# Joined gate and up products, and experts split in place with four through DRAM, in a Mamba block with a mixture of experts

**Profiler page.** One profiled execution on the slowest core, in us unless ns is written; L12 is line 12 of the kernel. 1 busy time (PEld: TensorE's weight loads), 2 busy tenths in 40 slices (PEclk: granted clock), 3 DMA queues, 4 the chain that ended last, 5 costly groups with the idle time before them and its releaser, 6 DMA issues.

```text
span 760.8 us, 13878 instructions
## 1 busy us (share of the span) xinstructions
PE 649.2 (85%) x4078; PEld 574.3 (75%) x4079; DVE 435.6 (57%) x818; ACT 327.8 (43%) x657; POOL 236.4 (31%) x263
## 2 busy tenths in 40 slices
PE   3869989989989686989999988899999999999930
PEld 3658768868877575778888877888888888988830
DVE  6766888897877488775656564333333333333325
ACT  3744764864763252334445452333333333333311
POOL 2033254253154213367501051223322232223114
PEclk9979999999999689899999999999999999999985
DMA  5200000000000074453767737416143244311036
GB/s 210 104 1 1 8 16 8 8 14 7 7 15 15 21 260 159 204 209 117 289 250 276 300 133 294 173 41 248 34 146 137 86 199 161 119 41 41 21 114 238
DMA packets 25693, 89.89 MB, mean 118 GB/s; under 512 B 4480, under 2 KB 14720, under 8 KB 23488
## 3 DMA queue, kind: packets, MB, share of 16 engines
q1 hardware_dynamic: 20896, 79.28, 27.2%
q0 software_dynamic: 4768, 10.25, 4.3%
HBM read 56.58 MB, written 32.94 MB: 118 GB/s over the span
## 4 chain that ended last, share of the span: by engine, by line
PE 73%; DVE 11%; issue 6%; ACT 5%; DMA 3%; SPq 0%; DVEq 0%; POOL 0%; ACTq 0%
PE bank L1322 19%; PE bank L1324 17%; PE bank L1323 17%; PE bank L1440 3%; PE bank L1650 3%; PE bank L1431 2%; PE bank L1415 2%; DMA chosen_y<-ry,slot_rows 2%; PE bank L1423 1%; DVE res L1315 1%; DVE hl L1069 1%; ACT xc L582 1%; DVE gate L1067 1%; PE bank L1449 1%; PE bank L1382 1%
## 5 line engine op out<-in xcount | busy, mean ns | idle before, releaser
L1322 PE MATMUL bank<-ring,xsh 128*128 x312 | 103.7, 332 | 25.0 <-issue 25.0
L1324 PE MATMUL bank<-ring,xsl 128*128 x312 | 96.7, 310 | 0.0
L1323 PE MATMUL bank<-ring,xsh 128*128 x312 | 96.3, 309 | 0.0
L1283 DVE TENSOR_TENSOR rh<-rg,bank 128x384 f32<-128x384 f32 x78 | 38.0, 488 | 93.2 <-PE bank L1324 93.2
L512 POOL DMA_INDIRECT pair<-xn_d,slot_token x39 | 37.6, 963 | 170.5 <-PE bank L1622 129.2
L1322 PEld LDWEIGHTS bank<-ring,xsh 128*128 128x128 f32 x312 | 59.2, 190 | 34.0 <-issue 34.0
L1274 DVE TENSOR_TENSOR rhl<-bank,rhh 128x384 fp32r<-128x384 f32 x78 | 38.2, 491 | 80.8 <-ACT rhh L777 80.8
L1322 PE MATMUL bank<-x2h,ring 128*128 (+1 forms) x160 | 64.6, 404 | 7.6 <-DVE gate L1067 5.9
L1323 PE MATMUL bank<-x2l,ring 128*128 (+1 forms) x160 | 64.0, 400 | 0.0
L1324 PE MATMUL bank<-x2h,ring 128*128 (+1 forms) x160 | 63.3, 396 | 0.0
L717 ACT ACTIVATE hh<-gate 128x512 fp32r<-128x512 f32 x40 | 25.3, 632 | 88.1 <-DVE gate L1067 88.1
(11 more groups left out here) (248 smaller groups left out, 1752.3 us busy)
## 6 DMA issues: line engine op xcount, KB each, us to landing
split_d<-ring SPq DMA_DIRECT2D x24, 960.0 KB, 4.1
ring<-split_d SPq DMA_DIRECT2D x6, 3840.0 KB
staging<-experts_dram SPq DMA_DIRECT2D x10, 1920.0 KB, 8.3
picked<-chosen_y SPq DMA_DIRECT2D x16, 256.0 KB, 5.7
xn_d<-xn SPq DMA_DIRECT2D x16, 128.0 KB, 1.7
out_dram<-res SPq DMA_DIRECT2D x8, 256.0 KB, 4.1
res<-u_dram SPq DMA_DIRECT2D x1, 1536.0 KB, 9.7
w_in_s<-w_in_dram SPq DMA_DIRECT2D x1, 1288.0 KB, 6.6
```

What stands on the lines that cost most here:

```text
L1283: dve.tensor_tensor(rh[:, off:off + w], rg[:, off:off + w], bank[2 * half + 1][:, 0:w], ALU.mult).then_inc(rh_ready, 1)
L1322: pe.matmul(out, ah, bh, start=start, stop=False)
L1323: pe.matmul(out, ah, bl, start=False, stop=False)
L1324: return pe.matmul(out, al, bh, start=False, stop=stop)
```

**Starting point.**

| what | value |
|---|---|
| time, median of 3 runs | 762.65 us |
| the profiled execution: its time, its span | 762.71 us, 760.8 us |
| TensorE matmuls | 649.2 us busy (85%), 4078 instructions |
| VectorE | 435.6 us (57%) |
| ScalarE | 327.8 us (43%) |
| GpSimd | 236.4 us (31%) |
| moved by DMA | HBM read 56.58 MB, written 32.94 MB |
| the chain that ended last | TensorE 73%, VectorE 11%, issue 6%, ScalarE 5%, DMA 3% |

**Task.**

```python
x = x + mamba2_mixer(layernorm(x))            # x: 4 x 512 tokens, 256 features
xt = layernorm(x).reshape(2048, 256)
scores = sigmoid(xt @ w_router.T)             # 8 experts
topk_w, topk_i = top_k(scores, 2);  topk_w = topk_w / sum(topk_w)
expert_e(t) = (silu(t @ wg[e].T) * (t @ wu[e].T)) @ wd[e].T      # 256 -> 640 -> 256
x = x + sum over the two chosen experts of topk_w * expert_e(xt)
      + sum over two shared experts of (silu(xt @ sg.T) * (xt @ su.T)) @ sd.T
```

**Modification.** The gate and up columns of 256 (256, 128) hidden features are now the moving data of one matmul of 512 (512, 256) columns into one PSUM bank, in three parts of a slot instead of two times two. All five transposes of a slot stand together, after the down products of the slot before. TensorE reads a place register once a slot and keeps it for the down products; it no longer waits for the loaded expert against a register, VectorE does, before it subtracts for that slot. A routed expert's raw weights are loaded into the low half of a place; ScalarE writes the rounded copy to the high half, VectorE subtracts in place. Experts 4 to 7 are saved to DRAM and loaded again later; experts 1, 0 and 2 stay in places 1, 2 and 0, and expert 3 is loaded when the shared stage is done and split in the first routed slots. GpSimd splits nothing.

```diff
-HALVES = ((0, 3 * P), (3 * P, 2 * P))
+THIRDS = ((0, 2 * P), (2 * P, 2 * P), (4 * P, P))
+PARTS = len(THIRDS)
...
-        ORDER = (2, 3, 4, 5, 6, 7, 0, 1)
-        STORED = NE - 2
-        STAGE_OF = (1, 0, 0, 1, 0, 1, 0, 1)
-        LOW_BY_POOL = (0, 1, 6)
+        ORDER = (4, 5, 6, 7, 1, 0, 2, 3)
+        PAIR = (2, 0, 2, 0, 1, 2, 0, 3)
+        STORED = 4
+        SPLITS = (((0,), (), (1,), ()), ((2, 3), (4,), (5, 6), (7,)), ((8, 9), (10,), (11, 12), (13,)),
+                  ((14, 15), (16,), (17, 18), (19,)), ((20, 21), (22,), (23, 24), (25,)), ((26,), (27,), (), ()))
 
         def part(j, i):
 
             at = slice(i * PART, (i + 1) * PART)
-            home = ring[:, place_of(ORDER[j]) if j >= STORED else place_of(0)]
-            return stage[STAGE_OF[j]][:, at], home[:, 0, at], home[:, 1, at]
+            return whole[PAIR[j]][:, at], ring[:, PAIR[j], 0, at], ring[:, PAIR[j], 1, at]
...
+            sp_.dma_start(stage[1][:], experts_d[NE + 1]).then_inc(stage_loaded[1], 16)
+            load_whole(0)
             sp_.wait_ge(numbers_ready, 5)
             sp_.dma_start(slot_row.rearrange("(p s) o -> p (s o)", p=P), no_row[:]).then_inc(rows_filled, 16)
...
+            sp_.wait_ge(wl_ready, NSH * PIECES)
+            load_whole(1)
+            save(0, 0, 4)
+            save(1, 0, 2)
+            saved(0)
+            load_whole(2)
+            save(1, 2, 4)
+            saved(1)
+            load_whole(3)
+            sp_.wait_ge(down_step, CH * IT)
+            load_whole(4)
+            sp_.wait_ge(rows_sent, 16 * TOPK * TILES)
+            sp_.dma_start(rows_f[:], slot_row.rearrange("(p s) o -> p (s o)", p=P)).then_inc(ring_loaded, 16)
+            save(2, 0, 4)
+            save(3, 0, 2)
+            saved(2)
+            load_whole(5)
+            save(3, 2, 4)
+            saved(3)
+            load_whole(6)
+            sp_.wait_ge(down_step, NSH * CH * IT)
+            load_whole(7)
...
-            for i in range(4):
-                sp_.wait_ge(part_saved[i], 16 * STORED)
-            for j in range(STORED, NE):
-                low, count = low_count(j)
-                sp_.wait_ge(low, count + 4)
-            load_split(2)
-            sp_.wait_ge(down_step, NSH * CH * IT)
-            load_split(3)
...
-            part_low(0)
-            part_low(1)
             pool.wait_ge(slots_ready, 1)
...
-            part_low(6)
...
+            routed_tile(1, True, (28, 29))
+            routed_tile(2, True, (30, 31))
+            with act.Fori(3, SLOTS - 1) as n:
...
+            def expert_loaded(n):
+
+                dve.wait_ge(ring_loaded, dve.value_load(need_i[0:1, bass.ds(n, 1)], min_val=16, max_val=16 * (NE - 1)))
...
             def routed_tile(n, more):
 
-                turned(n, 0)
+                turned(n)
                 gated_tile(n + 1, 0)
-                turned(n, 1)
                 gated_tile(n + 1, 1)
+                gated_tile(n + 1, 2)
                 if more:
+                    expert_loaded(n + 2)
                     turned_in(n + 2)
...
+            def tile_gate_up(n, third, place):
+
+                off, w = THIRDS[third]
+                if third == 0:
+                    pe.wait_ge(xsl_ready, n + 1)
+                for k in range(KT):
+                    last = three(bank[third][:, 0:2 * w], xsh[:, k, :], xsl[:, k, :], gate_up_weights(place, 0, k, off, w),
+                                 gate_up_weights(place, 1, k, off, w), k == 0, k == KT - 1)
+                last.then_inc(rg_ps, 1)
+
+            def tile_turn(n):
+
+                pe.wait_ge(rh_ready, PARTS * n + PARTS)
+                for i in range(IT):
+                    last = pe.transpose(bank[4 + i // 4][:, i % 4 * P:(i % 4 + 1) * P], rh[:, i * P:(i + 1) * P], ident[:])
                 last.then_inc(rht_ps, 1)
...
-            def routed_tile(n, side, more):
-                here = place_loaded(n)
+            def routed_tile(n, side, more, here, before_it):
+
                 tile_gate_up(n, 0, here)
-                tile_turn(n - 1, 1)
                 tile_gate_up(n, 1, here)
+                tile_gate_up(n, 2, here)
                 if more:
                     turn_in(n + 1, 1 - side)
-                tile_down(n - 1, place_at(n - 1))
-                tile_turn(n, 0)
-
-            routed_tile(1, 1, True)
+                tile_down(n - 1, before_it)
+                tile_turn(n)
+
+            routed_tile(1, 1, True, place_at(1), here)
             with pe.Fori(1, (SLOTS - 1) // 2) as m:
-                for side in range(2):
-                    routed_tile(2 * m + side, side, True)
...
+                before_it, here = place_at(2 * m - 1), place_at(2 * m)
+                routed_tile(2 * m, 0, True, here, before_it)
+                routed_tile(2 * m + 1, 1, True, place_at(2 * m + 1), here)
```

More of the change, by code:

```diff
@@ L151, in program @@
         ffn = ExitStack()
-        staging = ffn.enter_context(nc.sbuf_tensor("staging", [P, 2, WEXP], F32))
+        ahead_of, whole = [], []
+        for i in range(PLACES):
+            ahead_of.append(ffn.enter_context(nc.sbuf_tensor(f"ahead_of{i}", [P, WEXP], F32)))
+            whole.append(ffn.enter_context(nc.sbuf_tensor(f"whole{i}", [P, WEXP], F32)))
         ffn.close()
@@ L163, in program @@
         place_of = lambda e: (10 - e) % PLACES
-        stage = [staging[:, i, :] for i in range(2)]
+        stage = [ahead_of[0], whole[0]]
         wh, wl = ([ring[:, 2 * i + 1, j, :] for i in range(NSH)] for j in range(2))
@@ L246, in program @@
         xn2_saved = [sem(f"xn2_saved{i}") for i in range(2)]
-        xst_ps, xsh_ready, xsl_ready, rg_ps, ru_ps, rg_ready, rh_ready, rht_ps, rhh_ready, rhl_ready, ry_ps, ry_ready, ry_saved = (
-            sem(n) for n in ("xst_ps", "xsh_ready", "xsl_ready", "rg_ps", "ru_ps", "rg_ready", "rh_ready", "rht_ps", "rhh_ready", "rhl_ready", "ry_ps", "ry_ready", "ry_saved"))
+        xst_ps, xsh_ready, xsl_ready, rg_ps, rg_ready, rh_ready, rht_ps, rhh_ready, rhl_ready, ry_ps, ry_ready, ry_saved = (
+            sem(n) for n in ("xst_ps", "xsh_ready", "xsl_ready", "rg_ps", "rg_ready", "rh_ready", "rht_ps", "rhh_ready", "rhl_ready", "ry_ps", "ry_ready", "ry_saved"))
         xs_loaded = [sem(f"xs_loaded{i}") for i in range(2)]
-        part_loaded = [sem(f"part_loaded{i}") for i in range(2)]
-        part_high, pool_low, dve_low, ring_loaded = (sem(n) for n in ("part_high", "pool_low", "dve_low", "ring_loaded"))
-        part_saved = [sem(f"part_saved{i}") for i in range(4)]
+        whole_loaded = [sem(f"whole_loaded{i}") for i in range(PLACES)]
+        part_high, part_low, ring_loaded = (sem(n) for n in ("part_high", "part_low", "ring_loaded"))
+        part_saved = [[sem(f"part_saved{w}_{i}") for i in range(4)] for w in range(2)]
         GROUPS = 8
@@ L318, in _ @@
             sp_.wait_ge(wout_split, 2)
-            sp_.dma_start(stage[0], experts_d[NE]).then_inc(stage_loaded[0], 16)
+            sp_.dma_start(stage[0][:], experts_d[NE]).then_inc(stage_loaded[0], 16)
             with sp_.Fori(0, BATCH) as b:
@@ L329, in _, with load_whole @@
                 sp_.wait_ge(xn2_saved[i], 16 * TILES // 2)
-            def load_part(j):
-                if j >= 2:
-                    low, count = low_count(j - 2)
-                    sp_.wait_ge(low, count + 4)
-                sp_.dma_start(stage[STAGE_OF[j]], experts_d[ORDER[j]]).then_inc(part_loaded[STAGE_OF[j]], 16)
-            def save(j):
-                low, count = low_count(j)
+            def load_whole(j):
+                sp_.dma_start(whole[PAIR[j]][:], experts_d[ORDER[j]]).then_inc(whole_loaded[PAIR[j]], 16)
@@ L340, in save, with saved @@
+            def save(j, first, end):
+                for i in range(first, end):
+                    at = slice(i * PART, (i + 1) * PART)
+                    sp_.wait_ge(part_low, 4 * j + i + 1)
+                    sp_.dma_start(split_d[ORDER[j]][:, :, at], ring[:, PAIR[j], :, at].bitcast(F32)).then_inc(part_saved[PAIR[j] // 2][i], 16)
+            def saved(j):
                 for i in range(4):
-                    at = slice(i * PART, (i + 1) * PART)
-                    sp_.wait_ge(low, count + i + 1)
@@ L726, in part_high_of, with shared_and_split @@
             def part_high_of(j, i):
[L728 to L739, removed]
+                raw, high, _ = part(j, i)
+                act.wait_ge(whole_loaded[PAIR[j]], 16 * PAIR[:j + 1].count(PAIR[j]))
+                act.activation(high, raw, ACT.Copy).then_inc(part_high, 1)
+            def shared_and_split(par, q, parts=(), first=False):
                 for i in range(IT):
                     hidden(par, q, i, first)
-                    if i:
-                        for j, at in parts[(i - 1) * len(items):i * len(items)]:
-                            part_high_of(j, at)
+                    for m in parts[i] if i < len(parts) else ():
+                        part_high_of(m // 4, m % 4)
             act.wait_ge(stage_loaded[0], 16)
@@ L752, in _ @@
```

(155 more changed lines are left out.)

43 lines of the change are left out of this document (12 added, 31 removed).

**Predicted.** TensorE was taken to set the pace in the routed stage. Gains of 16 us (tiles), 8 (seam) and 3 (routing part), less 2 for the fourth expert's split, sum to 25 us: 738 us, range 723 to 753.

**Outcome.** Run time went down by 4.5%.

The kernel takes 727.95 us (median of 4 runs, 726.90 to 729.42) against 762.65 us before: the ratio is 0.9545, with a 95% interval of 0.9520 to 0.9571. One of the four runs of before was slow (939.56 us) and is left out; with it their median is 763.12 us.

A forecast was written before the change was run, and what follows sets the result against it.

The forecast's parts named there:

- shorter routed slots: Routed stage: about 0.4 us less on each of some 38 tiles, 16 us together.
- TensorE's idle gap in front of a slot's first product: Routed tiles: three register reads serve two tiles, so the 0.60 us gap halves, a gain of 0.3 us.
- joined products cost about the same: Routed gate and up products: 18 matmuls for 24 with 7,680 columns kept, about the same 3.6 us a tile.
- the split of the last expert: First routed slots: splitting the fourth expert there gives back about 2 us.
- The routing part: GpSimd no longer subtracts beside VectorE there; this may give 3 us.
- The seam: With the splits gone, the first routed product starts soon after the last shared one, estimated 8 us earlier.
- nothing changes there: Shared stage: VectorE takes six parts a quarter instead of four and has the room, so no change.
- loads that come late behind saves: Expert loads arriving late behind the saves, named as a smaller possible loss, with no size given.
- The way to the other side: VectorE's new register read ends last: every tile 7.2 us or more, kernel 768 us; slower by over 2% had chance 0.06.

**Why the prediction was right, and where its terms were off.**

The prediction was 738 us with a range of 723 to 753; the kernel took 727.95 us against 762.65 us. The direction, the range and the two main mechanisms held: shorter slots, and VectorE free of GpSimd. The sizes did not: the slots' and the routing part's terms were too small by 8 and 11 us, the seam's was too large by 3, and a loss of some 7 us in the shared stage was put at nothing. That the time lies inside the range owes something to luck, as these errors have both signs.

**The main cause: shorter routed slots, 24.1 us.** The prediction took 16 us for it, with TensorE's idle gap in front of a slot's first product halved. In the trace the steady slot went from 6.87 us (the mean of the repeating 6.79, 6.90, 6.80 and 6.99) to 6.09 us, and the gap is gone, not halved. Over all slots TensorE's idle time marked as "issue" in front of first products went from 25.0 to 0.6 us. With TensorE's register reads and its wait on a register put back alone, a gap of some 0.4 us came back in front of every second slot (8.0 us in all), the slots' stretch grew by 13.1 us and the kernel took 740.04 us. With the 24 products a slot of before put back, and the two operations a slot of ScalarE and VectorE that go with them for three, it grew by 4.2 us and the kernel took 730.56 us. The remaining 6.8 us, if the effects add, belong to what neither run undid: all five transposes in one place behind the down products, and what comes of it. No run isolated that. That joined products cost about the same was right: 3.60 us for 3.69. (The prediction's 0.46 ns a column should read 0.475, 2.19 us over 4,608 columns; it changes the sum by nothing that counts.)

Why the reads left a gap is a reading of the instruction order, not a measurement of one read. Before, TensorE's queue read the load count and the place, with bounds checks on both, between the last transposes and the first product; after, it reads one place, or two, without bounds checks, and TensorE has five transposes to work off meanwhile instead of three. With fewer reads and that work longer, they are covered. The run with the reads put back fits: behind five transposes the same reads left 8.0 us of gaps, behind three 25.0.

Steady slots would have given 38 times 0.78, 29.6 us. Some 5.5 us of this were given back: four slots of 7.1 to 7.6 us and one of 8.1. In the first kind ScalarE waits for the one result buffer to be sent out, which takes 8.4 us instead of 2.4 where it stands behind the reload of an expert; those waits were 19.2 us in 5 times before, where one slot became longer by them (8.2 us), and are 26.4 us in 8 times after, where four did. The prediction did not have this. The 8.1 us slot holds the split of the last expert, where TensorE waits 1.8 us for VectorE; the prediction took 2 us for it.

**The routing part, 14.1 us.** The prediction gave it 3 us, and this is its largest miss in size. The mechanism was named, GpSimd's subtraction beside VectorE's, but the 3 us have no working; the one held-up operation that the prediction reads, at the seam, lost 1.9 us (2.63 us for 0.69). There are eight such subtractions in the routing part, and there VectorE is the chain: its busy time fell by 13.9 us, as much as the part did. With eight like them put back alone, with unused results, the third quarter began 15.0 us later and the kernel took 747.03 us. With ScalarE's eight copies put back instead, it took 726.34 us. A VectorE operation of 0.21 us lasted 2.28 us until GpSimd's ended. The Trainium skill has the rule for it on the page "SBUF — State Buffer", section "Who interferes with whom": VectorE and GpSimd share one port pair under an exclusive lock, and a VectorE operation with both inputs in SBUF contends with a GpSimd operation that reads SBUF, while one with at most one SBUF input, outside the modes that use both port pairs, does not. The trace agrees: in that run VectorE's gate product, whose second input is in PSUM, took at most 0.69 us in 40 times, and operations with two SBUF inputs stretched by about 2 us. Two TENSOR_SCALAR operations with one SBUF input, of 128x16 and 128x8, were held too (2.25 and 2.22 us); the same section counts `tensor_scalar` among those that can use both pairs. The stalls starved TensorE too: before, its granted clock from 300 to 340 us was 0.87, against 1.00 after.

**The seam.** The prediction had the first routed product start 8 us earlier there. From the start of the last shared down product to the first routed one it was 4.3 us before (456.43 to 460.73) and is 1.5 us after (447.66 to 449.18): 2.8 us. Another 2.2 us, a wait of TensorE for the subtraction that GpSimd had held up, went too. That is 5 us together, not 8. Only the last split, from 456.58 to 458.81 us, ran past the last shared product, which ended at 458.07; the 8 us counted all of them.

**The shared stage, "nothing changes there": the step that failed.** It was argued from VectorE's room, 25.17 us of 40 busy. The room was there. But the change splits in place, so a place must be saved before the next expert can be loaded into it, and ScalarE waits in order for that load with the gates behind it. From the third quarter's first addition to the last shared down product the time rose from 122.9 to 128.3 us, although the 2.2 us above went. TensorE's waits for the hidden parts there are 6.5 us, for 0.8 before. With the saves cut to 64 of 960 columns the stretch up to the first routed product took 7.3 us less than in the kernel after, and the kernel 719.74 us. The prediction's own remark on loads that come late behind saves was this; it belonged in the sum, at some 7 us. The row that hinted at it is DMA's share of 0.69 before, from 380 to 420 us, with one expert split a quarter; the change makes it one and a half. In 18 us slices the kernel after moves 403 and 404 GB/s. The Trainium skill, on the page "DMA: Bandwidth & Descriptors", section "Where 436 GB/s comes from", has a ceiling of 435 GB/s for the 16 ports to SBUF; the trace stays below it and comes near. The same section lets the memory's side, about 358 GB/s for one core, set the limit for transfers between HBM and SBUF; the measured 403 and 404 GB/s lie above that, with one core at work, and the measurement decides. With the splits only put off until the loads had come, and all saves in full, the stretch was 5.3 us shorter, which points to ScalarE's wait for the loads as the way in which the saves cost time. Yet the kernel took 726.40 us, since its slots took 3.3 us more and its mixer, untouched, 1.7 us more. The slots' part is TensorE waiting 3.1 us longer for the low part of h.

**The way to the other side**, a kernel of 768 us, was VectorE's new register read ending last in every slot. It does not: TensorE's waits for VectorE's subtraction of the incoming rows are one of 1.8 us, in the slot with the split.

Against the forecast's 25 us, measured by stretch it is 24.1 for the slots and 14.1 for the routing part, less 2.6 for the quarters with the seam and 0.6 for the end, and 0.1 ahead of them: 35.1 us in the spans.

**What to carry to other kernels.**

When GpSimd works on SBUF beside a VectorE that is in the chain, count its instructions: here each of eight, 2.7 us long, held one VectorE operation for some 2 us, and the chain became 16.1 us longer. When a split or a copy is made in place, draw the cycle of one place (load, work, save, next load) and compare it with the time per item; an in-order engine that waits for that load delays all that stands behind it. Register reads in front of a short burst of matmuls can show as "issue"; here fewer of them, with more work queued ahead of them, were hidden. A large load also delays a small transfer that is issued behind it: here the sends of results, 8.4 us for 2.4, each time an expert was reloaded.

**What the runs showed of the hardware.**

Runs of one kernel differ with the mean granted clock. With the splits put off, the kernel took 719.44 us at a mean clock of 0.963 and 726.01 to 727.20 us at 0.953 to 0.955. The mixer, the same work in every kernel here, shows it in the traces when the clock is read over the mixer alone. The first shared product stands at 264.67 us in the run with ScalarE's copies (clock 0.96 up to there), at 266.11 us with GpSimd's subtractions put back (0.95), at 267.27 us before and 267.20 us after (0.94), and at 268.87 to 269.04 us in the runs with the products not joined, the splits put off and the reads put back (0.93). So differences of 3 us between these kernels are read from stretches between two points of the traces, and not from totals.
